# A graph layer's scatter loop: two PSUM banks for the edge features in turn, and rows evicted two slots at a time from three banks

### What is the reference?

```python
def _L0_gnn_ref(x, edge_index, edge_attr, W_down, b_down, W_time, b_time, W_fusion, b_fusion, W_up, b_up):
    n = x.shape[0]                                             # 12500 nodes, 256 wide
    node_feat = relu(x @ W_down.T + b_down)                    # 64 wide
    time_feat = relu(edge_attr @ W_time.T + b_time)            # 212500 edges, 32 -> 64
    src = edge_index[0]                                        # sorted by dst, so src is in no order
    sums = segment_sum(time_feat, src, num_segments=n)
    counts = segment_sum(ones, src, num_segments=n)
    node_time_feat = sums / maximum(counts, 1.0)[:, None]
    fused = relu(concatenate([node_feat, node_time_feat], axis=-1) @ W_fusion.T + b_fusion)
    return x + fused @ W_up.T + b_up

x = x + _L0_gnn_ref(layernorm(x), edge_index, edge_attr_32, ...)
x = x + _L0_ffn_ref(layernorm(x)[None], ...)[0]
```

### Which lines change?

The features get two banks in turn (banks 3 and 4), so that a step's chain can start while the chain of the step before is not through. The first rectified copy and the first subtraction of step s + 1 now run in step s, the second rectified copy at the end of step s, and only the second subtraction and the third copy in step s + 1 itself. The rows are no longer moved a group (three slots of 196 columns in two banks) at a time, but two slots to one bank, three banks in turn; so there are six evictions of 2 x 196 a step for four of 3 x 196, and six semaphore counts for four. The row buffers become pairs, eight in all for nine before; a scatter of a group waits for the eviction that holds its last slot.

```diff
@@ -92,7 +92,7 @@
             return ctx.enter_context(nc.semaphore(name))
 
 
-        NATTR, NPAY, NROWS, NDEST, NTB, NSLOT, NXA, NIB = 3, 3, 9, 4, 4, 3, 4, 4
+        NATTR, NPAY, NROWS, NDEST, NTB, NSLOT, NXA, NIB = 3, 3, 8, 4, 4, 3, 4, 4
         s_w, s_src, s_src_g, s_src_rest, s_zero_ends, s_ends_up = sem("s_w"), sem("s_src"), sem("s_src_g"), sem("s_src_rest"), sem("s_zero_ends"), sem("s_ends_up")
         s_attr = [sem(f"s_attr{i}") for i in range(NATTR)]
         s_scatter = [sem(f"s_scatter{i}") for i in range(NROWS)]
@@ -242,7 +242,9 @@
         slot_hot = [carve([TS, BLOCK * P], f16) for _ in range(NSLOT)]
         begun = [carve([GS, P], f16) for _ in range(NSLOT)]
         dest = [carve([GS], i32) for _ in range(NDEST)]
-        row_buf = [carve([BLOCK, PW], bf16) for _ in range(NROWS)]
+        row_pair = [carve([2 * BLOCK, PW], bf16) for _ in range(NROWS // 2)]
+        US = GS * BLOCK // 2
+        assert NROWS % 2 == 0 and GS % 2 == 0 and BLOCK == 3 and 2 * PW <= 512
         iota_lo = carve([NODES_A_BUCKET], bf16)
         shared_from = top[0]
         tab = [carve([CL, CR, ROW], bf16) for _ in range(NTB)]
@@ -454,9 +456,12 @@
                     done += sort_work(b, i)
                     i += 1
 
-        ZB, SB, MB = 4, (5, 6), 7
-        moved8 = moved[:].rearrange("p (s c) -> p s c", c=256)
-        z = bank[ZB][:, :].rearrange("p (t a) -> p t a", a=A)
+        ZB, SB, MB = (3, 4), (5, 6), 7
+        NMV = 3
+
+        def z_of(s):
+            return bank[ZB[s % 2]][:, :].rearrange("p (t a) -> p t a", a=A)
+
         dest_ps = bank[MB][:, 400:400 + GS]
 
         def part_of_pay(s, c0, n):
@@ -467,6 +472,12 @@
 
         def scattered(n):
             return 16 * (n // NROWS + 1)
+
+        def last_unit(n):
+            return (BLOCK * (n + 1) - 1) // 2
+
+        def row_of(n):
+            return row_pair[n // 2 % (NROWS // 2)][:, BLOCK * (n % 2):BLOCK * (n % 2 + 1), :]
 
         def sum_bank(t, c):
             return bank[SB[t % 2]][:, c * BW:(c + 1) * BW]
@@ -527,8 +538,8 @@
             for n in range(NATTR):
                 load_attr(n)
             for step in range(n_steps):
-                if step and step + NATTR - 1 < NS:
-                    load_attr(step + NATTR - 1)
+                if step + NATTR < NS:
+                    load_attr(step + NATTR)
                 for a, name in node_at.get(step, []):
                     if name == "load":
                         if a >= NXA:
@@ -626,29 +637,30 @@
 
             def features(s):
                 e.wait_ge(s_attr[s % NATTR], 16 * (s // NATTR + 1))
-                if s:
-                    e.wait_ge(s_low, s)
+                if s >= 2:
+                    e.wait_ge(s_low, s - 1)
                 for q in range(3):
                     w = min(3, TS - 3 * q) * A
-                    mm = e.matmul(bank[ZB][:, q * 3 * A:q * 3 * A + w], attr_in[s % NATTR][0:ONES_AT + 1, q, :], wt[:, 0:w], start=q == 0, stop=True, skip_group_check=True)
+                    mm = e.matmul(bank[ZB[s % 2]][:, q * 3 * A:q * 3 * A + w], attr_in[s % NATTR][0:ONES_AT + 1, q, :], wt[:, 0:w], start=q == 0, stop=True, skip_group_check=True)
                 mm.then_inc(s_z, 1)
 
-            def move(s, a):
-                n = GS * s + a
-                if a == 0:
+            def move(s, b):
+                u = US * s + b
+                if b == 0:
                     e.wait_ge(s_low, s + 1)
                     e.wait_ge(s_lo, s + 1)
                     e.wait_ge(s_slot, s + 1)
-                if n >= 2:
-                    e.wait_ge(s_rows, n - 1)
-                for h in range(BLOCK):
+                if u >= NMV:
+                    e.wait_ge(s_rows, u - NMV + 1)
+                for i in range(2):
+                    a, h = divmod(2 * b + i, BLOCK)
                     for j in range(GT):
                         t = GT * a + j
-                        mm = e.matmul(moved8[:, 4 * (n % 2) + h, 0:PW], slot_hot[s % NSLOT][:, t, h * P:(h + 1) * P], upper(s, 0, PW)[:, t, :], start=j == 0, stop=j == GT - 1)
+                        mm = e.matmul(bank[u % NMV][:, i * PW:(i + 1) * PW], slot_hot[s % NSLOT][:, t, h * P:(h + 1) * P], upper(s, 0, PW)[:, t, :], start=j == 0, stop=j == GT - 1, skip_group_check=True)
                 mm.then_inc(s_moved, 1)
 
             def take_off(s, c0):
-                return e.matmul(z, minus_ident[:], upper(s, c0, A), start=False, stop=True, skip_group_check=True)
+                return e.matmul(z_of(s), minus_ident[:], upper(s, c0, A), start=False, stop=True, skip_group_check=True)
 
             def find_rows(s):
                 k = part_of[s]
@@ -684,26 +696,27 @@
             e.wait_ge(s_w, 16)
             e.wait_ge(s_attr_one, 1)
             features(0)
+            features(1)
             e.wait_ge(s_one, NPAY)
+            e.wait_ge(s_high, 1)
+            take_off(0, 0).then_inc(s_less_high, 1)
             for step in range(n_steps):
                 s = step
                 moving = 0 <= s - 1 < NS
                 chunks = [(k, n, c) for k, n in turn_at.get(step, []) if 0 <= n < loads[k] for c in range(CL)]
                 if moving:
                     move(s - 1, 0)
-                if s < NS:
-                    e.wait_ge(s_high, s + 1)
-                    take_off(s, 0).then_inc(s_less_high, 1)
-                if moving:
                     move(s - 1, 1)
-                third = -(-len(chunks) // 3)
-                for k, n, c in chunks[:third]:
-                    add_up(k, n, c)
                 if s < NS:
                     e.wait_ge(s_mid, s + 1)
                     take_off(s, MID).then_inc(s_less_mid, 1)
                 if moving:
                     move(s - 1, 2)
+                third = -(-len(chunks) // 3)
+                for k, n, c in chunks[:third]:
+                    add_up(k, n, c)
+                if moving:
+                    move(s - 1, 3)
                 if 0 < s < NS:
                     e.wait_ge(s_dest, s)
                     for a, done in node_at.get(step - 1, []):
@@ -732,12 +745,17 @@
                     turn_codes(*code_at[step])
                 if s < NS:
                     find_rows(s)
+                if s + 1 < NS:
+                    e.wait_ge(s_high, s + 2)
+                    take_off(s + 1, 0).then_inc(s_less_high, 1)
+                if moving:
+                    move(s - 1, 4)
                 for k, n, c in chunks[third:2 * third]:
                     add_up(k, n, c)
-                if s + 1 < NS:
-                    features(s + 1)
+                if s + 2 < NS:
+                    features(s + 2)
                 if moving:
-                    move(s - 1, 3)
+                    move(s - 1, 5)
                 for k, b in bucket_at.get(step, []):
                     count_bucket(k, b)
                 if step in sizes_at:
@@ -1171,7 +1189,7 @@
                 if s == 0:
                     e.wait_ge(s_const, 2)
                 if s >= NSLOT:
-                    e.wait_ge(s_moved, GS * (s - NSLOT + 1))
+                    e.wait_ge(s_moved, US * (s - NSLOT + 1))
                 code8 = codes.rearrange("p g j u -> p (g j) u")[:, s * TS:(s + 1) * TS, :]
                 e.tensor_tensor(in_pairs(slot_hot[s % NSLOT]), pairs(iota_16, TS), each_pair(code8, BLOCK * P), ALU.is_equal).then_inc(s_slot, 1)
 
@@ -1435,13 +1453,16 @@
 
         def scalar_program(e):
             def relu_z(s, c0):
-                return e.activation(part_of_pay(s, c0, A), z, ACT.Relu)
-
-            def keep_rows(n):
-                e.wait_ge(s_moved, n + 1)
-                if n >= NROWS:
-                    e.wait_ge(s_scatter[n % NROWS], scattered(n - NROWS))
-                e.activation(row_buf[n % NROWS], moved8[:, 4 * (n % 2):4 * (n % 2) + 3, 0:PW], ACT.Copy).then_inc(s_rows, 1)
+                return e.activation(part_of_pay(s, c0, A), z_of(s), ACT.Relu)
+
+            def keep_rows(s, b):
+                u = US * s + b
+                e.wait_ge(s_moved, u + 1)
+                pair, i = divmod(u, BLOCK)
+                for n in ((2 * pair,), (2 * pair + 1,), (2 * pair + 1,))[i]:
+                    if n >= NROWS:
+                        e.wait_ge(s_scatter[n % NROWS], scattered(n - NROWS))
+                e.activation(row_pair[pair % (NROWS // 2)][:, 2 * i:2 * i + 2, :], bank[u % NMV][:, 0:2 * PW].rearrange("p (h w) -> p h w", w=PW), ACT.Copy).then_inc(s_rows, 1)
 
             def keep_codes(b, q):
                 q += sort_cuts[b]
@@ -1460,7 +1481,7 @@
             def relu_high(s):
                 e.wait_ge(s_z, s + 1)
                 if s >= NPAY:
-                    e.wait_ge(s_moved, GS * (s - NPAY + 1))
+                    e.wait_ge(s_moved, US * (s - NPAY + 1))
                 relu_z(s, 0).then_inc(s_high, 1)
                 e.activation(pay[s % NPAY][:, :, LO:LO + 2], b3d(lo[:, s * TS:(s + 1) * TS], TS, 2), ACT.Copy).then_inc(s_lo, 1)
 
@@ -1475,21 +1496,23 @@
             e.wait_ge(s_lo_all, 1)
```

(27 more changed lines are left out.)

### What did one profiled run look like?

One profiled execution on the slowest core, in us unless ns is written; L12 is line 12 of the kernel. 1 busy time (PEld: TensorE's weight loads), 2 busy tenths in 40 slices (PEclk: granted clock), 3 DMA queues, 4 the chain that ended last, 5 costly groups with the idle time before them and its releaser, 6 DMA issues.

```text
span 2246.8 us, 78514 instructions
## 1 busy us (share of the span) xinstructions
PE 2092.6 (93%) x29478; PEld 1769.6 (79%) x29502; DVE 1857.7 (83%) x5547; ACT 1320.4 (59%) x2811; POOL 1190.8 (53%) x940
## 2 busy tenths in 40 slices
PE   5788878899999999999999999978879999999998
PEld 1677666799999899999989999978766666667676
DVE  9898878899999899999968888869986767677675
ACT  2687768677777867777787777720004444444443
POOL 0678788887777787777777777730001111111110
PEclk7899989999999999999999999989999999999999
DMA  2244444678888667787768788757750212121211
GB/s 82 87 129 126 156 144 136 179 226 230 243 247 241 191 207 229 224 265 234 225 194 231 229 245 254 230 166 206 209 179 22 64 43 64 43 64 43 64 43 38
DMA packets 251780, 361.16 MB, mean 161 GB/s; under 512 B 35216, under 2 KB 225354, under 8 KB 250222
## 3 DMA queue, kind: packets, MB, share of 16 engines
q1 hardware_dynamic: 207972, 236.08, 38.4%
q0 software_dynamic: 43200, 119.22, 14.4%
q10 hardware_dynamic: 234, 0.85, 0.1%
HBM read 208.01 MB, written 197.15 MB: 180 GB/s over the span
## 4 chain that ended last, share of the span: by engine, by line
PE 71%; DVE 11%; DMA 5%; issue 4%; ACT 4%; DVEq 3%; POOL 1%; SPq 0%; ACTq 0%; POOLq 0%
PE bank L676 18%; PE moved L647 15%; PE bank L763 10%; PE bank L633 7%; PE moved L776 6%; PE bank L651 3%; DMA table<-arena 3%; DMA arena<-table 2%; DVEq L1080 2%; DVE arena L1176 2%; DVE arena L995 2%; PE bank L803 2%; DVE arena L996 2%; PE bank L660 1%; ACT arena L1444 1%
## 5 line engine op out<-in xcount | busy, mean ns | idle before, releaser
L1644 POOL DMA_INDIRECT table<-arena x832 | 1069.3, 1285 | 370.0 <-issue 271.4
L1444 ACT ACTIVATE arena<-moved 128x588 bf16<-128x588 f32 x832 | 547.2, 661 | 193.3 <-PE moved L647 155.2
L647 PE MATMUL moved<-arena 128*128 128x196 bf16 x4992 | 598.2, 256 | 7.6 <-ACT arena L1444 6.4
L647 PEld LDWEIGHTS moved<-arena 128*128 128x128 f16 x4992 | 459.3, 99 | 82.1 <-ACT arena L1444 14.3
L1438 ACT ACTIVATE arena<-bank 128x512 f32<-128x512 f32 x624 | 372.5, 597 | 203.5 <-PE bank L633 156.5
L1176 DVE TENSOR_TENSOR arena<-arena 128x3072 f16<-128x3072 f16 x208 | 364.2, 1751 | 29.0 <-PE moved L647 27.7
L1097 DVE TENSOR_TENSOR sums<-sums,bank 128x130 f32 x960 | 271.8, 283 | 105.2 <-PE bank L676 78.2
L676 PE MATMUL bank<-arena 128*128 128x64 bf16 (+1 forms) x8640 | 326.0, 194 | 29.1 <-DVE arena L1077 14.0
L676 PE MATMUL bank<-arena,w_all 128*128 128x64 bf16 (+1 forms) x8640 | 323.5, 193 | 10.7 <-DVE sums L1097 5.2
L676 PEld LDWEIGHTS bank<-arena 128*128 128x128 bf16 x8640 | 303.3, 98 | 34.0 <-DVE arena L1077 23.3
L676 PEld LDWEIGHTS bank<-arena,w_all 128*128 128x128 bf16 x8640 | 301.7, 98 | 14.9 <-issue 8.6
(11 more groups left out here) (234 smaller groups left out, 2536.7 us busy)
## 6 DMA issues: line engine op xcount, KB each, us to landing
arena<-table SPq DMA_DIRECT2D x320, 441.0 KB
arena<-in_attr SPq DMA_DIRECT2D x208, 144.0 KB
table<-arena POOLq DMA_INDIRECT x832
x_ln<-arena SPq DMA_DIRECT2D x98, 128.0 KB
arena<-in_x SPq DMA_DIRECT2D x97, 128.0 KB
arena<-x_ln SPq DMA_DIRECT2D x24, 512.0 KB, 4.7
out_rows<-arena SPq DMA_DIRECT2D x24, 512.0 KB, 3.3
fused_node<-arena SPq DMA_DIRECT2D x98, 32.0 KB
```

The source lines that it names most:

```text
L647: mm = e.matmul(moved8[:, 4 * (n % 2) + h, 0:PW], slot_hot[s % NSLOT][:, t, h * P:(h + 1) * P], upper(s, 0, PW)[:, t, :], start=j == 0, st ...
L1444: e.activation(row_buf[n % NROWS], moved8[:, 4 * (n % 2):4 * (n % 2) + 3, 0:PW], ACT.Copy).then_inc(s_rows, 1)
L1644: e.indirect_dma_start(out=tables[k], out_offset=bass.IndirectOffsetOnAxis(ap=dest[s % NDEST][:, a:a + 1], axis=0), in_=row_buf[n % NROWS] ...
```

### How fast was the old version?

| | us |
|---|---|
| median of 3 runs | 2244.94 (2243.11 to 2246.87) |
| the profiled execution | 2248.56, span 2246.8 |
| TensorE (PE) busy | 2092.6 (93%) |
| VectorE (DVE) busy | 1857.7 (83%) |
| ScalarE (ACT) busy | 1320.4 (59%) |
| GpSimd (POOL) busy | 1190.8 (53%) |

### What was predicted before the run?

The prediction took GpSimd (160 to 450 us) and TensorE (450 to 1500 us) to bound the step loop. With 1 us from the chain and 1 to 3 from smoother feeding: 2245 - 3, about 2242 us, range 2230 to 2253.

### Did it help?

Change in run time: +0.5%.

| | us |
|---|---|
| before, median of 8 runs beside the new kernel | 2245.8 (2243.11 to 2247.63) |
| after, median of 8 runs | 2257.56 (2252.06 to 2260.03) |
| ratio after to before | 1.005 (95% interval 1.0039 to 1.0061) |
| the profiled execution after | 2261.11, span 2259.3 |

What follows compares the result with a forecast made beforehand.

Steps and rivals of the forecast that it cites:

- GpSimd is what bounds the stretch up to 450 us: From 160 to 450 us, scatters plus 0.3 us issue gaps fill 278 of 290 us, so TensorE's waits are off the path.
- Behind 450 us the chain's waits are hardly 1 us: TensorE loses 17.1 us before 450 us and 17.6 us from 200 to 1550 us, so hardly 1 us lies later.
- Busy 98%: TensorE from 450 to 1500 us: busy 343.45 and 339.29 of 350 us, taken as near its limit.
- The change removes the waits of the chain: TensorE's waits in the chain relu, subtract, relu, subtract go away; 1 us of gain counted on the path.
- ScalarE can hold 0.4 us more a step: Six evictions of 392 elements for four of 588 add 0.4 us a step; ScalarE is busy 257.49 of 350 us.
- The way to the other side: Eight row buffers and later evictions starve GpSimd by 0.05 us a step over 208 steps: 2255 us; chance of slower 0.23.

### Why was the prediction wrong?

**Predicted was 2242 us, no change or a little faster; measured was 2257.56 us, 0.5% slower (ratio 1.0039 to 1.0061).** The main cause is that TensorE comes to the subtractions before ScalarE has made the copy that they need. The change put the first subtraction of the next step right behind the row finding (the small matmuls that find where the step's rows go), while ScalarE has that copy behind the third copy and the third eviction of this step. Late means by how much a matmul starts behind the one ahead of it, less what usually lies between them. In the 141 of steps 52 to 206 that hold sums TensorE was late at the subtractions by 12.6 us for 4.7 before, and these steps took 14.3 us more. In the 13 steps without sums it was late by 12.3 us for 7.1, and this cost nothing: GpSimd's scatters and the gaps between them fill those steps, which took 1.2 us less. With only that copy one place earlier in ScalarE's list the kernel took 2247.4 us for 2257.6. With only the subtraction one place later in TensorE's list the ratio to the kernel before was 1.002 for 1.005. Two places later, just ahead of the features, the kernel took 2239.75 us, below the kernel before (ratio 0.9958 to 0.9982), but of those 18 us lateness is only 5; 12 come from a float32 weight load of the features that now lies under the long subtraction, a gain that has nothing to do with why the change was slower.

- **GpSimd is what bounds the stretch up to 450 us: right as far as the runs show.** The prediction gave nothing to TensorE's 17 us of waits for the copies there. They did not go away, they rose to 30.8 us, and steps 0 to 52 still took 333.3 us for 331.5. In the other versions of the change with four x buffers these steps took 328.6 to 334.4 us, one trace each, so an effect of the order of a few us is not ruled out.
- **Behind 450 us the chain's waits are hardly 1 us: wrong, and the step that failed first.** The prediction took the difference of two totals of waits, 17.1 us from 160 to 450 us and 17.6 from 200 to 1550. These begin at different times: 2.3 us of the first lie ahead of 200 us, so 2.8 us lie behind 450. And the wait list counts only what shows behind modelled ends of matmuls. By the starts of the matmuls TensorE was late at the subtractions by 11.8 us even before. "Busy 98%" was read as full, when it was a mean with small waits drawn as work. The Trainium skill ("Perfetto Trace Analysis", "Identifying the Most-Contended Engine") says that the share of time that matmuls are busy is no good measure of how close TensorE is to its limit, as pipelined instructions look smaller in the trace. That the share misleads this trace confirms, but the other way round: a subtraction is drawn 0.40 us long, and the next start comes 0.24 us behind its own.
- **"The change removes the waits of the chain": wrong, the step that cost the sign.** It took for granted that two banks remove the waits and never laid the two engines' lists side by side. A second bank lets the next step's chain begin early only if both lists begin it early with room between the links. Here TensorE's list reaches the subtraction before ScalarE's list reaches its copy, and the waits rose: at the subtractions of steps 52 to 206 from 11.8 to 24.9 us.
- **ScalarE can hold 0.4 us more a step: right in its size, wrong in what follows.** An eviction of 392 elements took 0.508 us in the mean (estimated 0.5), and ScalarE was busy 259.60 of 350 us. A share of 74% says that it has time, not that the copy which TensorE waits for is next in its list. With the rows part of the change alone (one feature bank, the chain at about its old places, but only four matmuls of moves between its subtractions for six), the kernel took 2260.7 us (ratio 1.0043 to 1.0087), and TensorE was late at the subtractions by 29.1 us. So the six evictions in new places were not free, and cost as much as the whole change.
- **The way to the other side, GpSimd starved by eight buffers and later evictions, at 2255 us: the right time for a mostly wrong reason.** From 450 to 1480 us GpSimd did wait more for evictions (74.9 us in 117 waits before, 126.6 in 226 after), but its gaps between scatters that are put down to nobody fell by 32.1 us, so its idle time rose by only some 20 us. The kernel before with eight buffers took 2247.9 us (ratio 1.0 to 1.0024, so 0 to 5 us), and delaying the third eviction in favour of the copy made the changed kernel faster. A link to the buffers there may be, in another way: ScalarE was sometimes held by a scatter ahead of the copy, and 10.1 of the 24.9 us at the subtractions lie shortly behind such an eviction. That is a coincidence in time, read from the trace, and no run shows it as a cause.

What stays open: why the rows part costs 0.26 to 0.53% even with the links of the chain well apart (2258.0 us beside 2249.1), when the lateness at the subtractions is then down to 13.0 us. Against the trace before, that kernel's trace has 2.9 us more ahead of step 52 and 5.2 us more in the steps with sums, of which 1.8 are at the subtractions. The held evictions are one candidate and six evictions for four another. The kernel with ten row buffers was to tell them apart, and could not, as the x buffer that it gave up cost 77 us by itself. A kernel with two feature banks and the old rows part was not tried: the old rows part takes four banks, the sums two and the small results one, and only one is left. So what the second feature bank gives by itself is not shown.

### What carries over to other kernels?

When an exchange between two engines is moved, write both in-order lists side by side and count what stands between a link and the one it needs, on both engines; a spare bank helps only as far as both lists use it. Do it for each kind of step, and ask first which engine fills that kind: the steps without sums showed the longest waits of TensorE and lost nothing, as GpSimd filled them. Judge TensorE by the distances of matmul starts, not by busy shares or by the wait list alone: waits under about 0.1 us in each of 154 steps add up to what a change is worth. And the sum of waits removed is not the gain: of 13.9 us of lateness taken from the subtractions by the earlier copy 6.7 came back at the moves and sums, and of 17.8 us by the later subtraction 12.8.

### What did the runs show of the hardware that was not expected?

- A float32 weight load (0.19 us) is hidden if a long matmul stands ahead of it. Behind 65-column sums the second feature matmul came 0.241 us behind the first, behind the 512-column subtraction 0.167 us. That is 0.077 us a step and 12 us over 154 steps, for an order that changes no work.
- One buffer less for a load at which SyncE had not stood before cost 3.5%: with the rows part alone the ratio went from 1.0065 to 1.0422 with three x buffers for four. Behind step 52 SyncE issues the x, attribute and table loads from one in-order list, and it stood 476.6 us at the load of x; the sums, which need the tables, were late by 67.9 us for 3.3.
